# One edge group in sixteen: source rows read from SBUF columns at register addresses in place of indirect DMAs

## What was changed

The last group of each lap is no longer gathered by GpSimd. Its 512 indices go to one partition (`src_list`). During steps 0 to 12 of the lap ScalarE copies 256 columns of the feature-major node array, VectorE the other 256, each a 96x1 instruction whose source address is a register; the registers are loaded four at a time. TensorE turns the 96x512 columns into rows (layer 1 multiplies by `Wpre` and ScalarE applies the Gelu while writing `gat`; layer 3 multiplies the columns by `Wm1a` straight into the pre-activation). Two node arrays take turns as `x^T` and as the sum, and each layer begins with a copy from one to the other, split between ScalarE and VectorE. The indices for GpSimd come eight groups to a DMA, and GpSimd itself waits for the window of each slot. The layer-1 MLP is spread over six steps, as layer 3's was, and the first two laps of a layer are a loop of whole laps.

```diff
+COPIED = 4
+QUAD = 4
+QUADS = COPIED * P // QUAD
+ACT_QUADS = 64
+COPY_STEPS = 13
...
+def edges_copied(position, first, last):
+    if position >= COPY_STEPS:
+        return []
+    n = last - first
+    mine = range(first + position * n // COPY_STEPS, first + (position + 1) * n // COPY_STEPS)
+    return [range(QUAD * q, QUAD * (q + 1)) for q in mine]
+
+def column(place):
+    return place % COPIED * P + place // COPIED
...
-            def gather_group(l, table, g):
-                q = g.slot(SLOTS)
-                pool.wait_ge(idx_loaded[q], slot_value(g, l, 16))
+            def gather_group(l, table, g, early=False):
+                q = gat_slot(g)
+                if copied(g) and COPIED == J:
+                    return
+                if g.slot(SLOTS) == 0:
+                    pool.wait_ge(idx_loaded[g.slot(LAP) // SLOTS], lap_value(g, l, 16))
+                if l == 3:
+                    pool.wait_ge(pre_ready, g.value(1, 1))
+                elif not early:
+                    pool.wait_ge(window_added, g.value(1, l * G + 1))
                 pool.nop(nofuse=True)
-                gather(table, q, q, gathered[q])
+                gather(table, q, g.slot(LAP), gathered[q], COPIED if copied(g) else 0)
...
+            def rows_of_columns(l, g):                               # TensorE, layers 0 to 2, step 13
+                wait_copied(l, g)
+                weights, rows = (wt("Wpre", D + 1), D + 1) if l == 1 else (ident[0:D, 0:D], D)
+                for j in range(COPIED):
+                    mm = pe.matmul(ps[ROWS[l]][:, j * D:(j + 1) * D], cols[0:rows, j * P:(j + 1) * P], weights,
+                                   start=True, stop=True)
+                mm.then_inc(cols_used, 1)
...
+            def copy_columns(l, g):                                  # ScalarE
+                position = g.slot(LAP)
+                if position == 0:
+                    act.wait_ge(list_loaded, lap_value(g, l, 16))
+                    act.wait_ge(cols_used, lap_value(g, l))
+                    act.nop(nofuse=True)
+                for quad in edges_copied(position, 0, ACT_QUADS):
+                    _, nodes = nc.values_load_multi_w_load_instructions(
+                        src_list[0:1, quad.start:quad.stop], engines=(mybir.EngineType.Activation,), ...)
+                    for place, node in zip(quad, nodes):
+                        ins = act.activation(cols[0:D, column(place):column(place) + 1],
+                                             XT[l][:, bass.ds(node, 1)], ACT.Identity)
+                if position == COPY_STEPS - 1:
+                    ins.then_inc(act_copied, 1)
+
+            def write_rows(l, g):                                    # ScalarE, layers 0 to 2, step 13
+                act.wait_ge(cols_used, lap_value(g, l, plus=2))
+                act.wait_ge(window_added, g.uses(LAP).value(LAP, l * G + SLOTS))
+                act.activation(gat[:, SLOTS, 0:COPIED * D], ps[ROWS[l]][:, 0:COPIED * D],
+                               ACT.Gelu if l == 1 else ACT.Identity).then_inc(rows_made, 1)
...
+            def copy_columns(l, g):                                  # VectorE
...
+                for quad in edges_copied(position, ACT_QUADS, QUADS):
...
+                        ins = dve.tensor_copy(cols[0:D, column(place):column(place) + 1],
+                                              XT[l][:, bass.ds(node, 1)])
...
```

More of the change, by code:

```diff
@@ L101, in laps @@
         yield Step(s), None, None
-    with eng.Fori(0, 2 * lap // SLOTS) as i:
-        for s in range(SLOTS):
-            yield Step(lag + s, i, SLOTS), None, None
+    with eng.Fori(0, 2) as i:
+        for s in range(lap):
+            yield Step(lag + s, i, lap), None, None
     with eng.Fori(0, n_chunks - 2) as i:
@@ L116, in due @@
 def due(l, stage, own):
-    return stage is None or stage == (own if l == 3 else 0)
+    return stage is None or stage == (own if l in (1, 3) else 0)
+def edges_copied(position, first, last):
[6 more added lines that the diff above has]
+    return place % COPIED * P + place // COPIED
 def build(nc, a, n_nodes, n_groups):
@@ L128, in build @@
     BEFORE = 2 * LAP + first_step(LAP) + 1
-    assert CA * NCH == N and LAP * (NCH + 1) == G and LAP % (2 * SLOTS) == 0
+    LAPS = G // LAP
+    assert CA * NCH == N and LAP * LAPS == G and LAPS == NCH + 1 and LAP == 2 * SLOTS
     GP = G // 4
@@ L219, in build @@
         prep_done = sem("prep_done")
-        idx_loaded = [sem(f"idx_loaded{q}") for q in range(SLOTS)]
+        idx_loaded = [sem(f"idx_loaded{h}") for h in range(2)]
         attr_loaded = [sem(f"attr_loaded{q}") for q in range(SLOTS)]
-        gathered = [sem(f"gathered{q}") for q in range(SLOTS)]
+        gathered = [sem(f"gathered{q}") for q in range(SLOTS + 1)]
+        list_loaded = sem("list_loaded")
+        act_copied = sem("act_copied")
+        dve_copied = sem("dve_copied")
+        cols_used = sem("cols_used")
+        rows_made = sem("rows_made")
         row_loaded = [sem(f"row_loaded{q}") for q in range(ROWSLOTS)]
@@ L313, in slot_value, with copied, gat_slot, lap_value @@
             return g.uses(SLOTS).value(per, per * (layers * (G // SLOTS) + 1))
+        def copied(g):
+            return g.slot(LAP) == LAP - 1
+        def gat_slot(g):
+            return SLOTS if copied(g) else g.slot(SLOTS)
+        def lap_value(g, l, per=1, plus=1):
+            return g.uses(LAP).value(per, per * (l * LAPS + plus))
+        def gathered_value(g, l):
+            if copied(g):
+                return lap_value(g, l, 16 * (J - COPIED))
+            if g.slot(SLOTS) == SLOTS - 1:
+                return lap_value(g, l, 16 * J)
+            return slot_value(g, l, 16 * J)
         def is_general(eng):
@@ L323, in load_indices, with load_list @@
             def load_indices(l, g, early=False):
-                q = g.slot(SLOTS)
-                if l == 3:
-                    sp.wait_ge(pre_ready, g.value(1, 1))
+                h = g.slot(LAP) // SLOTS
+                if l == 3 and not (g.i is None and g.const == 0):
+                    sp.wait_ge(pre_ready, g.value())
                 elif not early:
-                    sp.wait_ge(window_added, g.value(1, l * G + 1))
-                sp.dma_start(idx[:, q, :], a["src_cols"][:, bass.ds(g.value(J), J)]).then_inc(idx_loaded[q], 16)
+                    sp.wait_ge(window_added, g.value(1, l * G))
+                sp.dma_start(idx[:, h * SLOTS:(h + 1) * SLOTS, :].rearrange("p s j -> p (s j)"),
+                             a["src_cols"][:, bass.ds(g.value(J), SLOTS * J)]).then_inc(idx_loaded[h], 16)
+            def load_list(l, g):
+                sp.wait_ge(act_copied, lap_value(g, l))
+                if ACT_QUADS < QUADS:
+                    sp.wait_ge(dve_copied, lap_value(g, l))
+                first = g.uses(LAP).value(LAP * J, (LAP - 1) * J)
+                sp.dma_start(src_list[:, :].rearrange("a (p j) -> a p j", j=COPIED),
+                             a["src_cols"][:, bass.ds(first, COPIED)].unsqueeze(0)).then_inc(list_loaded, 16)
             def load_attributes(l, g, early=False):
@@ L343, in load_attributes @@
                                  ).then_inc(attr_loaded[q], 16)
+            load_indices(0, Step(0), True)
             sp.dma_start(dst_rows_tmp, a["dst_groups"]).then_inc(dst_loaded, 16)
             sp.dma_start(dst_cols_tmp, a["dst_cols"]).then_inc(dst_loaded, 16)
-            for g in range(SLOTS):
-                load_indices(0, Step(g), True)
             half = WCOLS // 2
@@ L406, in _ @@
                         early = l == 0 and g.i is None and g.const < SLOTS
-                        if g.within(G) and not early:
+                        if l and g.i is None and g.const == 0:
                             load_indices(l, g)
+                        if g.slot(SLOTS) == SLOTS - 2 and g.back(-2).within(G):
+                            load_indices(l, g.back(-2))
+                        if g.slot(LAP) == 4 and g.within(G):
+                            load_list(l, g)
                         g_attr, g_rows = g.back(2 if l == 3 else 0), g.back(ROWSLOTS)
@@ L476, in _, with gather @@
                                channel_multiplier=1).then_inc(pool_consts, 1)
-            def gather(table, to, indices, done):
-                for j in range(J):
+            def gather(table, to, indices, done, first=0):
+                for j in range(first, J):
                     pool.indirect_dma_start(
@@ L503, in _ @@
                 with pool.If(general == 0):
-                    with pool.Fori(0 if l else 1, G // SLOTS) as i:
-                        for q in range(SLOTS):
-                            gather_group(l, table, Step(q, i, SLOTS))
+                    if l == 0:
+                        for g in range(SLOTS, LAP):
+                            gather_group(l, table, Step(g))
+                    with pool.Fori(0 if l else 1, LAPS) as i:
+                        for g in range(LAP):
```

(106 more changed lines are left out.)

75 lines of the change are left out of this document (37 added, 38 removed).

## The program it belongs to

```python
# layer 0:  msg = relu(x[src] + edge_attr_32 @ We + be)
# layer 1:  msg = gelu(x @ W_pre + b_pre)[src] * edge_attr_96
# layer 2:  msg = x[src]
# layer 3:  msg = (relu(cat(x[src], x[dst]) @ Wm1 + bm1) @ Wm2 + bm2) * edge_attr_96
# each:     aggr = segment_sum(msg, dst)
#           x = layernorm(x + mlp(x, aggr))      # layers 0 and 2 with a batch norm in the MLP
```

## Where the time went without the edit

| | before |
|---|---|
| time, median of 3 | 8870.18 us |
| span of the profiled execution (no time of its own was kept) | 8790.9 us |
| POOL busy | 6459.8 us, 73% |
| PE busy | 5327.6 us, 61% |
| DVE busy | 2234.4 us, 25% |
| ACT busy | 872.3 us, 10% |
| chain that ended last | POOL 63%, issue 23%, PE 10%, DVE 1%, DMA 1% |
| indirect gathers per layer | 1664 |

### Profiler output for the unedited kernel

One profiled execution on the slowest core, in us unless ns is written; L12 is line 12 of the kernel. 1 busy time (PEld: TensorE's weight loads), 2 busy tenths in 40 slices (PEclk: granted clock), 3 DMA queues, 4 the chain that ended last, 5 costly groups with the idle time before them and its releaser, 6 DMA issues.

```text
span 8790.9 us, 107091 instructions
## 1 busy us (share of the span) xinstructions
PE 5327.6 (61%) x25678; PEld 4228.1 (48%) x25678; DVE 2234.4 (25%) x6695; ACT 872.3 (10%) x1434; POOL 6459.8 (73%) x6773
## 2 busy tenths in 40 slices
PE   6777777777333333333333333333359999999999
PEld 5666666666322222222222222222247777676776
DVE  2222222223222222222211111111142323323323
ACT  1111111112100000000000000000031111111111
POOL 7777777775677777777677777777757777767766
PEclk9999999999999999999999999999996858857867
DMA  3222222221333333333211111111124434434433
GB/s 85 55 54 55 55 55 54 55 55 48 80 78 83 80 81 79 80 79 80 65 40 40 40 40 40 40 40 40 40 80 106 114 93 111 114 92 114 112 95 97
DMA packets 680841, 624.50 MB, mean 71 GB/s; under 512 B 408744, under 2 KB 531369, under 8 KB 680585
## 3 DMA queue, kind: packets, MB, share of 16 engines
q0 software_dynamic: 212992, 327.58, 15.9%
q1 hardware_dynamic: 467793, 296.27, 12.4%
HBM read 598.60 MB, written 24.58 MB: 71 GB/s over the span
## 4 chain that ended last, share of the span: by engine, by line
POOL 63%; issue 23%; PE 10%; DVE 1%; DMA 1%; POOLq 0%; ACT 0%; SPq 0%; DVEq 0%; ACTq 0%
POOL gat L481 63%; PE ps L607 3%; PE ps L605 3%; PE ps L548 2%; PE ps L541 2%; DVE nrm L887 0%; PE ps L664 0%; DVE st L867 0%; DMA aggT<-in_xT 0%; POOLq L489 0%; PE ps L573 0%; DMA gat<-tab_a,idx 0%; POOLq L504 0%; PE ps L566 0%; DMA idx<-in_src_cols 0%
## 5 line engine op out<-in xcount | busy, mean ns | idle before, releaser
L541 PE MATMUL ps<-hot,msg 128*96 128x64 f32 x9984 | 1699.3, 344 | 1547.9 <-DVE msg L983 1094.2
L541 PEld LDWEIGHTS ps<-hot,msg 128*96 128x96 f32 x9984 | 1541.9, 252 | 1702.0 <-issue 1150.6
L481 POOL DMA_INDIRECT gat<-tab_a,idx x1664 | 1608.8, 967 | 595.8 <-issue 493.9
L481 POOL DMA_INDIRECT gat<-tab_h,idx x1664 | 1611.6, 969 | 517.1 <-issue 506.8
L481 POOL DMA_INDIRECT gat<-in_x,idx x1664 | 1598.5, 961 | 517.1 <-issue 505.6
L481 POOL DMA_INDIRECT gat<-tab_x,idx x1664 | 1576.0, 947 | 527.0 <-issue 506.8
L541 PE MATMUL ps<-hot,gat 128*96 128x64 f32 x3328 | 637.2, 373 | 1328.8 <-DMA gat<-tab_x,idx 1328.8
L541 PEld LDWEIGHTS ps<-hot,gat 128*96 128x96 f32 x3328 | 567.7, 275 | 1427.1 <-issue 1325.9
L859 DVE TENSOR_TENSOR aggT<-aggT,ps 96x64 f32 x1664 | 362.1, 218 | 2329.2 <-PE ps L541 2059.9
L548 PE MATMUL ps<-w,attr 33*128 33x96 f32 x3328 | 840.0, 431 | 29.6 <-issue 29.6
L548 PEld LDWEIGHTS ps<-w,attr 33*128 33x128 f32 x3328 | 740.1, 325 | 111.8 <-issue 66.0
(11 more groups left out here) (89 smaller groups left out, 2206.8 us busy)
## 6 DMA issues: line engine op xcount, KB each, us to landing
attr<-in_attr SPq DMA_DIRECT2D x832, 192.0 KB
drow<-in_dst_rows SPq DMA_DIRECT2D x416, 128.0 KB
idx<-in_src_cols SPq DMA_DIRECT2D x1664, 2.0 KB
gat<-in_x,idx POOLq DMA_INDIRECT x1664
attr<-in_attr0T SPq DMA_DIRECT2D x416, 64.0 KB
gat<-tab_h,idx POOLq DMA_INDIRECT x1664
gat<-tab_x,idx POOLq DMA_INDIRECT x1664
gat<-tab_a,idx POOLq DMA_INDIRECT x1664
```

The source lines that it names most:

```text
L481: pool.indirect_dma_start(out=gat[:, to, j * D:(j + 1) * D], out_offset=None, in_=table, in_offset=bass.IndirectOffsetOnAxis(ap=idx[:, ind ...
L541: mm = pe.matmul(ps[b][0:D, 0:WIN], lhs[:, j * D:(j + 1) * D], hot[:, g.slot(4), j * WIN:(j + 1) * WIN], start=(j == 0), stop=(j == J - 1))
```

## Forecast, written ahead of the run

GpSimd's gathers were taken to bound layers 0 to 2 and PE layer 3. From 8870 us, 393 us of gathers came off and 120 us were given back: 8597, say 8600 us, between 8400 and 9130.

## Measured

The kernel now needs 14.6% more time.

The kernel after the change takes 10128.73 us (median of 4 runs, 10119.72 to 10132.27) against 8849.5 us before (median of 4, 8792.06 to 8872.36). The ratio is 1.1464, 95% interval 1.1409 to 1.1518: slower. The forecast was 8600 us, 8400 to 9130.

A forecast was written before the change was run, and what follows sets the result against it.

The forecast's parts named there:

- next to nothing: Layer 3: PE sets the pace and loses little work, so taking out gathers saves next to nothing there.
- The saving in gathers: Layers 0 to 2: 104 fewer gathers per layer save about 131 us each, together 393 us.
- Mostly hidden loads: Each lap: register loads run under the previous copies; ScalarE needs 62 us, VectorE 59, so GpSimd keeps the pace.
- A sum of busy time alone: Each lap, loads unhidden: VectorE's copies and loads 64 us plus own work 19 us, 83 against 75 of gathers.
- 120 us given back for VectorE and layer starts: Layer 3, where VectorE has 27 us a lap of its own, and layer starts: about 120 us added back.
- The way to the other side: All 104 laps: loads hold the queue, both engines need about 83 us or more; some 9180 us; slower: 0.39.
- ScalarE was feared equally: Each lap, loads unhidden: ScalarE's copies and loads 76 us plus about 10 us of its own, 86 us.

## Review

### Why the prediction was wrong

The kernel got slower, 10128.73 against 8849.5 us, because of the column copies at register addresses, VectorE's above all: with VectorE's left out it takes 8881.7 us, with ScalarE's left out 10129.84, and with both left out, and all else of the change kept, 8368.64. The forecast of 8600 us failed in three steps: it took the register loads to be hidden, it put VectorE's waits at nothing, and it took layer 3 to lose next to nothing. (A lap is 16 groups of 512 edges, 26 laps a layer; the time of a layer runs from its first to its last gather, in one profiled execution of each kernel.)

- **The saving in gathers was sized about right.** The forecast took 131 us out of each of layers 0 to 2, 393 us together. With all copies left out these layers got shorter by 121, 112 and 130 us, 364 us together, and layer 3 by 84 us, where next to nothing was forecast: with 64 gathers a lap put back there and no copies it took 2205 us, with 60 and no copies 2110, so PE did not set that layer's pace alone.

- **"Mostly hidden loads" is the first step that failed.** The forecast priced VectorE's copies at 157 ns and each load at 0.37 us, saw that together with its own work (19 us a lap in layer 0) this came to 83 us against the 75 us of the gathers, and then took the loads to run under the copies. They do not: each load of four registers holds VectorE's queue for 342 ns, and placing it ahead of the copies of the previous four left the time at 10117.97 us, against 10128.73. A four costs 0.83 us, 53 us a lap. Copies from fixed columns, with no register work, take 65 ns each on VectorE in place of the 123 ns (0.49 / 4) at register addresses, and layers 0 to 2 then fall to 1981, 2017 and 1953 us, the pace of the gathers.

- **A sum of busy time alone is the second step that failed.** Even with loads unhidden, the measured prices give 53 + 19 = 72 us, under the 75 us of the gathers; the lap of layer 0 took 92.8. The missing 21 us are waits of VectorE: 5.9 us a lap for PE's window sums, 5.8 for the MLP's round trip through PE and ScalarE (130.6 us in 22.6 laps), 3.9 for PE's edge product, and 5.5 for which the wait view names nothing. Some 3 of these are one pause a lap, in which the trace shows packets of the DMA queue for instructions: that queue moved 12.14 MB, against 0.27 before the change. The wait for the MLP was there before (130.5 us), hidden under 1045.5 us of waiting for gathers. An engine that becomes the bound brings its waits along.

- **Layer 3 is the third step that failed, and the largest.** The forecast saw that PE sets the pace there, at a mean clock of 0.73, and concluded that the change would do next to nothing there, with 120 us given back for VectorE and layer starts. It lost 763 us. PE's pace is not given but depends on being fed: at 2.4 GHz it needs 3.59 us a group, at 1.2 GHz 6.78 us. Before, it ran for up to 95 us at the upper level on groups gathered in advance. With twenty copies and their loads in a step, VectorE makes the one-hot matrix of the destinations too late, PE waits 1.2 us, its clock falls, and it spends 222 or 341 us at the lower level for every 10 us at the upper: a mean of 0.52, and 113.7 us a lap. With layer 3 handed back to GpSimd it took 2205 us at 0.72. Either engine's copies are enough: with ScalarE's alone it took 2636 us, with VectorE's alone 2957, with both 2957, with neither 2110. The length of a step is not the whole of it: with copies from fixed columns a step fits PE's 3.59 us, and the layer still took 2622 us, because VectorE's pauses of 3.15 and 2.12 us in a lap made PE wait 6.61 us.

- **The way to the other side was named, but mis-sized.** The forecast gave 9180 us if the loads held the queue, from 3 us a lap in every layer. Layer 0 lost 12 us a lap, layers 1 and 2 2 to 3, layer 3 29: the clock was not in it.

- **ScalarE was feared equally** (86 us a lap in the forecast). Its load takes 308 ns, and four copies with their load take 0.73 us, 47 us a lap beside some 10 of its own, which fits: with its copies left out the time is 10129.84 us, unchanged. Only once VectorE is relieved does it show, in layer 3, through pauses of some 3 us.

Two things stay open: what keeps the clock down in layer 3 so long once it has fallen, with PE busy 195.04 of 200 us (8620 to 8820 us), and whether the pauses would go if the code of a lap were shorter with the same copies in it.

### What to carry to other kernels

Price work at register addresses by the engine's queue, not by its busy time: here the loads and address computations appear there, ran in series with the copies they feed, and a one-column copy took 123 ns in place of 65 before the load was counted. Before moving work from a bound engine to an idle one, add up the receiver's waits as well, since the slack that hides them is what the move uses up. And where TensorE sets the pace, look at its granted clock and at what feeds it: here a helper slower than TensorE's step at the upper level cost 29 us a lap, and with steps short enough its pauses once a lap still cost 20 against no copies. When a loop grows by many small instructions, look at the bytes of the instruction queue as well.

### What the hardware showed that was not expected

- A load of four registers from SBUF held VectorE's queue for 342 ns (median of 6656) and ScalarE's for 308 ns; the kernel before's load for the window, on VectorE, took 305 ns. The Trainium skill ("DMA: Bandwidth & Descriptors", section "Latency and other measured facts") gives about 600 ns as the floor of a `tensor_load`; these rows are little over half of it, so the measurement decides here.
- TensorE stayed at 1.2 GHz for up to 570 us while it was busy: in 7100 to 7650 us PE was busy 539.35 of 550 us at a granted clock of 0.50. In layer 2 it was busy 34% of the time at 1.00. The Trainium skill ("TensorE: Matmul & The Clock Gate", Part 1, "What's actually happening") says that activity releases the throttle; by that, layer 3 would run at the upper level and PE, at 3.59 us a group, would not bound it, which this trace does not show.
- The clock in layers 1 and 2 costs nothing where VectorE sets the pace: with the loads placed ahead PE stood at 0.50 from 2574 us on through both layers, and they took 2173 and 2154 us, against 2177 and 2156 us at 1.00 in the kernel after.
- One-column copies on two engines took the instruction queue from 33 packets (0.27 MB) to 1482 (12.14 MB), and each of these engines then paused for some 2 to 3 us about once a lap. With both engines' copies left out it moved 38 packets. The packets lie at the pauses; that they cause them was not tested.
